# One kernel, first stage split into two passes over the tiles

## The edit

The first stage is split in two loops over the tiles. The first loop takes the norms, transposes, left and right products, planes, right sums and inputs of all ten tiles; transposed norms of all tiles are kept in SBUF. The second loop takes value, key and query products and the values-by-keys sum, and after each tile but the first it adds one group of the sums of tiles 0 to 2 (first group, second group, rest). The chunk bounds are computed ahead of the first norm instead of behind the first tile. Key norms, the bias split and most of the centring of the expert queries' weights move from the first stage and the prologue to the second loop; denominators, mixed projection and the first projections come after it. Loads are reordered: edge bounds lead on another queue, inputs and the first two weights come ahead of the other three, expert weights are loaded in five transfers with counters of their own, and queries and right sums are spilled from two buffers each. The expert stage's iterations are as before, except that right sums and queries are loaded in the other order. The diff is cut to its core.

```diff
@@ tiles
-        R = arena[0:T, 5120:10240].rearrange("p (t d) -> p t d", d=D)
-        qT = arena[:, 10240:15240].rearrange("p (n w) -> p n w", n=NT)
+        xnT = arena[:, 5120:10120].rearrange("p (n k t) -> p n k t", n=NT, k=KC)
+        hT = arena[:, 10120:15120].rearrange("p (n k t) -> p n k t", n=NT, k=KC)
...
+        Rb = (side[0:T, 1536:2048], res[:, :])
+        qb = (yT[:, :, :].rearrange("p k t -> p (k t)"), GT[:, :, :].rearrange("p k t -> p (k t)"))
...
@@ sync: transfers
+            load_x(0, 1, x0_loaded)
+            sp.dma_start(WlT, w_first[:, 0, :, :]).then_inc(first_loaded[0], 16)
+            load_x(1, 2, x1_loaded)
+            load_x(2, 3, x2_loaded)
+            sp.dma_start(WrT, w_first[:, 1, :, :]).then_inc(first_loaded[1], 16)
+            load_x(3, NT, x_loaded)
             sp.dma_start(ecol[:, 0:NC], dst_cols).then_inc(ecol_loaded, 16)
             sp.dma_start(icol[:, 0:NC], src_cols).then_inc(ecol_loaded, 16)
+            sp.dma_start(WvT, w_first[:, 3, :, :]).then_inc(first_loaded[3], 16)
+            sp.dma_start(WkT[:, :, :], w_first[:, 2, :, :]).then_inc(first_loaded[2], 16)
+            sp.dma_start(WqryT, w_first[:, 4, :, :]).then_inc(first_loaded[4], 16)
             sp.dma_start(projT[:, :, :], w_proj).then_inc(proj_loaded, 16)
+            sp.dma_start(wbig[:, 2, :, :], w_ffn[:, 2, :, :]).then_inc(ffn_loaded[2], 16)
+
+            for i in range(NT):
+                u = i % 2
+                sp.wait_ge(p_low, i + 1)
+                sp.dma_start(planes[i * T:i * T + T, :], parts[:, u, :, :].rearrange("p s c -> p (s c)"))\
+                    .then_inc(plane_stored[u], 16)
+                sp.wait_ge(r_out, i + 1)
+                sp.dma_start(R_kept[i * T:i * T + T, :], Rb[u]).then_inc(R_spilled[u], 16)
+                sp.wait_ge(xs_ready, i + 1)
+                sp.dma_start(x_kept[i * T:i * T + T, :], xs[:, i, :]).then_inc(x_spilled, 16)
...
+            for g in range(2):
+                sp.dma_start(wbig[:, g, :, :], w_ffn[:, g, :, :]).then_inc(ffn_loaded[g], 16)
+            for u in range(2):
+                sp.wait_ge(R_spilled[u], 16 * (NT // 2))
+            sp.wait_ge(x_spilled, 16 * NT)
+            load_rows(0)
...
+            for i in range(NT):
+                sp.wait_ge(q_out, i + 1)
+                sp.dma_start(q_kept[i, :, :], qb[i % 2]).then_inc(q_spilled[i % 2], 16)
+                if i in (4, 7):
+                    load_rows((i - 1) // 3)
+            sp.wait_ge(qry_ps, NT)
+            for g in (3, 4):
+                sp.dma_start(wbig[:, g, :, :], w_ffn[:, g, :, :]).then_inc(ffn_loaded[g], 16)
+            for u in range(2):
+                sp.wait_ge(q_spilled[u], 16 * (NT // 2))
+            load_queries(0)
+            sp.dma_start(up[:, :, :], e_up[0:512, :].rearrange("(j p) d -> p j d", p=128)).then_inc(up_loaded, 16)
+            load_queries(1)
...
@@ scalar
+            transposed(0)
+            for i in range(NT):
+                u = i % 2
+                act.wait_ge(p_ps, i + 1)
+                if i >= 2:
+                    act.wait_ge(plane_stored[u], 16 * (i // 2))
+                nc.scalar.activation(parts[:, u, 0, :], ps[0:T, 2 + 2 * u, :], ACT.Copy).then_inc(p_high, 1)
+                if i + 1 < NT:
+                    transposed(i + 1)
                 act.wait_ge(p_out, i + 1)
                 nc.scalar.activation(parts[:, u, 1, :], rest, ACT.Copy).then_inc(p_middle, 1)
+
+            def sums_out_first(m):
+                act.wait_ge(agg_ready, m + 1)
+                act.wait_ge(mean_out, m + 1)
+                nc.scalar.activation(gnn, ps[0:T, 7, :], ACT.Copy)
+                nc.scalar.activation(cnt[:, 0:1], degree_first, ACT.Copy).then_inc(agg_out, 1)
+
+            act.wait_ge(xs_ready, NT)
+            for i in range(NT):
+                u = i % 2
+                if i in (4, 7):
+                    sums_out_first((i - 4) // 3)
+                act.wait_ge(kv_done, i)
+                act.wait_ge(v_ps, i + 1)
+                nc.scalar.activation(vS, ps[0:T, 2, :], ACT.Copy).then_inc(v_out, 1)
+                act.wait_ge(k_ps, i + 1)
                 nc.scalar.activation(kS, ps[0:T, 4, :], ACT.Relu).then_inc(k_out, 1)
+                act.wait_ge(qry_ps, i + 1)
+                if i >= 2:
+                    act.wait_ge(q_spilled[u], 16 * (i // 2))
+                nc.scalar.activation(qb[u], ps[:, 3, 0:4 * T], ACT.Relu).then_inc(q_out, 1)
+            sums_out_first(2)
...
@@ vector
...
+            chunk_ends()
+            chunk_windows()
+            dve.wait_ge(x0_loaded, 32)
+            deviation(0, 0, xs[:, 0, :])
+            first_norm(0)
+            second_norm(0)
+            group_bounds()
+            dve.wait_ge(x1_loaded, 32)
+            deviation(1, 0, xs[:, 1, :])
+            transposed(0)
+            first_norm(1)
+            second_norm(1)
+            dve.wait_ge(x2_loaded, 32)
+            deviation(2, 0, xs[:, 2, :])
+            for i in range(NT):
+                u = i % 2
                 dve.wait_ge(p_high, i + 1)
                 dve.wait_ge(p_low, i)
+                nc.vector.tensor_tensor(rest, ps[0:T, 2 + 2 * u, :], parts[:, u, 0, :], ALU.subtract).then_inc(p_out, 1)
+                if i + 2 < NT:
+                    first_norm(i + 2)
+                if i + 1 < NT:
+                    transposed(i + 1)
                 dve.wait_ge(p_middle, i + 1)
                 nc.vector.tensor_tensor(parts[:, u, 2, :], rest, parts[:, u, 1, :], ALU.subtract).then_inc(p_low, 1)
+                if i + 2 < NT:
+                    second_norm(i + 2)
+                if i + 3 < NT:
+                    if i == 0:
+                        dve.wait_ge(x_loaded, 32)
+                    deviation(i + 3, 0, xs[:, i + 3, :])
+                dve.wait_ge(r_ps, i + 1)
+                if i >= 2:
+                    dve.wait_ge(R_spilled[u], 16 * (i // 2))
+                nc.vector.tensor_tensor(Rb[u], ps[0:T, 3 + 2 * u, :], bl_bc, ALU.add).then_inc(r_out, 1)
...
+                onehots(0)
+                center_weights(2, need, done)
+                center_weights(0, need, done)
+                center_weights(1, need, done)
+                dve.wait_ge(keys_tr, 1)
+                nc.vector.tensor_copy(knT[:, :, :], ps[:, 0, :].rearrange("p (f e) -> p f e", f=2)).then_inc(knT_ready, 1)
+                expert_constants()
                 onehots(1)
+                add_neighbours(0, need, done, x1[:, 0, :])
+                onehots(2)
+                add_neighbours(1, need, done, x1[:, 1, :])
...
+
+                dve.wait_ge(kv_closed, 1)
+                nc.vector.tensor_copy(ksum[:, :], ps[:, 6, 0:4]).then_inc(attn_ready, 1)
+                dve.wait_ge(attn_ready, 1)
+                nc.vector.tensor_tensor(Kb[:, :, :], ksum[:, :].unsqueeze(2).to_broadcast([128, 4, 128]),
+                                        bmask[:, :].unsqueeze(1).to_broadcast([128, 4, 128]), ALU.mult)\
+                    .then_inc(attn_ready, 1)
+                nc.vector.tensor_tensor(Mb[:, :, :], ps[:, 5, :].rearrange("p (g c) -> p g c", g=4),
+                                        bmask[:, :].unsqueeze(1).to_broadcast([128, 4, 128]), ALU.mult)\
+                    .then_inc(attn_ready, 1)
+                add_neighbours(2, need, done, x1[:, 2, :])
                 attend(0, need, done)
                 sum_up(0, need, done)
+                norm_x1(0, True)
+                center_weights(3, need, done)
                 attend(1, need, done)
                 sum_up(1, need, done)
                 attend(2, need, done)
...
@@ tensor
+            transposes(0)
+            pe.wait_ge(window_ready, 1)
+            for n in range(2):
+                last = nc.tensor.transpose(ps[0:1, 6, NT * n:NT * n + NT], window[:, n:n + 1], ident[0:NT, 0:NT])
+            last.then_inc(window_tr, 1)
+            for i in range(NT):
+                u = i % 2
                 pe.wait_ge(first_loaded[0], 16)
-                product(2, hT[u], WlT)
-                pe.wait_ge(q_out, i + 1)
+                pe.wait_ge(hT_ready, i * 4 + 4)
+                if i >= 2:
+                    pe.wait_ge(p_out, i - 1)
+                product(2 + 2 * u, hT[:, i, :, :], WlT, p_ps)
+                if i + 1 < NT:
+                    transposes(i + 1)
                 pe.wait_ge(first_loaded[1], 16)
-                product(3, hT[u], WrT)
-                pe.wait_ge(xnT_ready, i + 2)
-                pe.wait_ge(k_out, i + 1)
+                if i >= 2:
+                    pe.wait_ge(r_out, i - 1)
+                product(3 + 2 * u, hT[:, i, :, :], WrT, r_ps)
...
+            pe.wait_ge(p_out, NT)
+            pe.wait_ge(r_out, NT)
+            pe.wait_ge(bounds_ready, 1)
+            nc.tensor.matmul(ps[:, 5, :], zero16[:, 0:128], zero16[:, :], start=True, stop=False)
+            nc.tensor.matmul(ps[:, 6, 0:4], zero16[:, 0:128], zero16[:, 0:4], start=True, stop=False)
+            for i in range(NT):
```

(217 more changed lines are left out.)

323 lines of the change are left out of this document (94 added, 229 removed).

## What the kernel has to compute

```python
xn = layernorm(x)
# graph layer
h = layernorm(xn) * gamma + beta
mean = segment_sum(h[src], dst, N) / max(count(dst), 1)
gnn = relu(mean @ W_l.T + b_l + h @ W_r.T) + xn
# linear attention, 16 heads of 32
q, k, v = relu(xn @ Wq.T), relu(xn @ Wk.T), xn @ Wv.T
vk = sum_n [v, 1](n, c) * k(n, d)
mix = ((q @ vk)[:-1] / ((q @ vk)[-1] + 1e-15)) @ proj.T + bias
x = x + gnn + mix
# experts: 8 heads of queries, top 16 of 256 keys twice, top 16 of the pairs
y = layernorm(x)
s0, s1 = scores of l2norm(layernorm(y @ Wq.T + bq) halves) against l2norm(keys0), l2norm(keys1)
w, fi = softmax(top16(pairs of top16(s0), top16(s1)))
out = x + sum over fi of gelu(y . down[fi]) * w * up[fi]
```

## Where the time went without the edit

| what | before |
|---|---|
| median of 3 runs (lowest to highest) | 1127.88 us (1127.37 to 1130.52) |
| the profiled execution's own time | 1129.19 us |
| its span | 1127.4 us |
| its mean granted TensorE clock | 0.868 |
| TensorE matmul busy | 933.8 us, 83% |
| VectorE busy | 777.6 us, 69% |
| GpSimd busy | 415.1 us, 37% |
| ScalarE busy | 313.7 us, 28% |
| software DMA queue (indirect gathers) | 70.79 MB, 20.0% of 16 engines |

### Profiler output for the unedited kernel

One profiled execution on the slowest core, in us unless ns is written; L12 is line 12 of the kernel. 1 busy time (PEld: TensorE's weight loads), 2 busy tenths in 40 slices (PEclk: granted clock), 3 DMA queues, 4 the chain that ended last, 5 costly groups with the idle time before them and its releaser, 6 DMA issues.

```text
span 1127.4 us, 15880 instructions
## 1 busy us (share of the span) xinstructions
PE 933.8 (83%) x4698; PEld 582.7 (52%) x4725; DVE 777.6 (69%) x2683; ACT 313.7 (28%) x633; POOL 415.1 (37%) x481
## 2 busy tenths in 40 slices
PE   3999999946667898997988989979889899793606
PEld 1556566521223645654665556556656566563405
DVE  3544333130283847898997987989979889989891
ACT  1121122100002453135242251252422515424020
POOL 4022112025565153445466355454563522312000
PEclk9989999977889998699798897998988889786656
DMA  7522121176766023322333343223333400000000
GB/s 242 158 82 72 41 72 51 56 282 216 231 213 219 1 74 95 112 94 84 112 118 121 105 124 112 94 85 112 118 118 101 132 1 10 1 10 1 10 0 10
DMA packets 29962, 109.66 MB, mean 97 GB/s; under 512 B 4003, under 2 KB 7447, under 8 KB 28479
## 3 DMA queue, kind: packets, MB, share of 16 engines
q0 software_dynamic: 14400, 70.79, 20.0%
q1 hardware_dynamic: 14539, 37.18, 10.1%
q10 hardware_dynamic: 948, 0.79, 0.3%
HBM read 94.65 MB, written 14.08 MB: 96 GB/s over the span
## 4 chain that ended last, share of the span: by engine, by line
PE 59%; issue 13%; DMA 9%; POOL 8%; DVE 5%; ACT 4%; POOLq 2%; SPq 0%; DVEq 0%; ACTq 0%
PE ps L1242 13%; PE ps L1337 10%; PE ps L1111 10%; DMA arena<-planes,islot 7%; POOL arena L375 5%; PE ps L1277 4%; PE ps L1222 4%; PE ps L1194 3%; PE ps L1345 3%; PE ps L1136 3%; PE ps L1286 1%; POOL side L423 1%; DMA arena<-in_x 1%; PE ps L1143 1%; PE ps L1266 1%
## 5 line engine op out<-in xcount | busy, mean ns | idle before, releaser
L375 POOL DMA_INDIRECT arena<-planes,islot x180 | 213.0, 1183 | 83.7 <-issue 49.0
L1242 PE MATMUL ps<-wbig,xnT 128*125 128x512 f32 x320 | 152.9, 622 | 5.4 <-ACT xnT L537 5.4
L1194 PE MATMUL ps<-arena 128*128 128x512 bf16 x513 | 140.3, 407 | 2.7 <-issue 1.2
L1337 PE MATMUL ps<-arena 128*128 128x16 f16 (+1 forms) x1260 | 118.6, 243 | 18.2 <-issue 10.3
L1337 PEld LDWEIGHTS ps<-arena 128*128 128x128 f16 x1260 | 118.3, 231 | 23.5 <-issue 15.3
L1277 PE MATMUL ps<-knT,side 128*125 128x256 f32 x320 | 90.5, 433 | 28.9 <-ACT side L558 28.9
L1242 PEld LDWEIGHTS ps<-wbig,xnT 128*125 128x125 f32 x320 | 61.5, 198 | 78.0 <-issue 69.8
L332 POOL TENSOR_TENSOR rs<-rs,minus_half 125x2 f32<-125x2 f32 (+1 forms) x60 | 44.9, 749 | 133.8 <-DVE rs L702 111.9
L1277 PEld LDWEIGHTS ps<-knT,side 128*125 128x125 f32 x320 | 66.6, 214 | 47.6 <-ACT side L558 31.2
L411 POOL TENSOR_TENSOR side<-side 128x500 f32<-128x500 f32 x40 | 42.5, 1062 | 123.7 <-ACT side L558 123.1
L568 ACT ACTIVATE arena<-ps 125x512 f32<-125x512 f32 x80 | 46.9, 598 | 112.9 <-PE ps L1277 112.9
(11 more groups left out here) (215 smaller groups left out, 1624.0 us busy)
## 6 DMA issues: line engine op xcount, KB each, us to landing
wbig<-in_w_first SPq DMA_DIRECT2D x5, 1024.0 KB, 15.2
wbig<-in_w_ffn SPq DMA_DIRECT2D x5, 1024.0 KB, 13.6
planes<-arena SPq DMA_DIRECT2D x10, 375.0 KB
arena<-planes,islot POOLq DMA_INDIRECT x180, 4.8
R_kept<-arena SPq DMA_DIRECT2D x10, 250.0 KB
x_kept<-arena SPq DMA_DIRECT2D x10, 250.0 KB
q_kept<-arena SPq DMA_DIRECT2D x10, 250.0 KB
arena<-q_kept SPq DMA_DIRECT2D x10, 250.0 KB, 5.5
```

The source lines that it names most:

```text
L375: nc.gpsimd.indirect_dma_start(rows[:, u, :], None, planes[:, :], bass.IndirectOffsetOnAxis(ap=islot[:, s, u:u + 1], axis=0)).then_inc(row ...
L1194: last = nc.tensor.matmul(ps[:, 7, :], d_ap, rows[:, u, D * j:D * j + D], start=False, stop=False, skip_group_check=True)
L1242: nc.tensor.matmul(ps[0:T, j % 2, :], yT[:, k, :], WqT[:, j, k, :], start=(k == 0), stop=False)
L1337: last = nc.tensor.matmul(ps[:, 5 + q // 32, 16 * (q % 32):16 * (q % 32) + 8 * a], Lh_flat[:, q::64], Hh[:, part, :, 0:a, q].rearrange("p ...
```

## A guess before measuring

TensorE was taken to bound the first 354 us, first full, then waiting for gathers. First expert queries at 311 us instead of 354, less 3 us, gave 40 us gained: 1088 us, range 1070 to 1108.

## Measured

The kernel now needs 5.1% less time.

The changed kernel takes 1071.36 us (median of 4 runs, 1068.69 to 1074.83) against 1129.02 us for the kernel before in the same comparisons: the ratio is 0.9491, with a 95% interval of 0.9459 to 0.9523. That is 57.7 us less. The profiled execution has a span of 1066.9 us and a mean granted TensorE clock of 0.883 (0.868 before).

What follows compares the result with a forecast made beforehand.

Steps and rivals of the forecast that it cites:

- pass one: First loop over the tiles: starts at about 25 us and takes 8.5 us a tile, 85 us for ten.
- pass two: Second loop over the tiles: 121.5 us of products, 47 us of sums, some 6 us of waits; ends at 285 us.
- The tail behind pass two: Serial steps from query load to transposes, hidden by gathers before: about 26 us, first expert queries at 311 us.
- What comes back in the expert stage: Expert stage: 3 us given back for projections that follow later; the stage itself unchanged.
- The strongest way to slower: Sums of three tiles: nine groups each still wait out their refill, 120 us stay, about 1145 us; slower 0.07.

## Review

### Why the prediction was right in its direction and 17 us off in size

The main cause of the gain is the overlap of gathers with products. With the sums of the first three tiles put back behind the second loop, and all else of the change kept, the kernel takes 1123.2 us instead of 1071.4: 51.9 of the 57.7 us are gone. In its trace the nine groups of sums take 93.4 us, where inside the loop they take about 40.5: 52.9 us more, which is about the whole loss. The prediction gave this cause (the value, key and query products fill the time in which TensorE waited for gathered rows), and the trace shows it: from 105 to 268 us TensorE is busy 161.28 of 163 us at a granted clock of 1.00, and no wait for rows is left, where there had been 38.7 us of such waits and a clock of 0.81 between the first stage and the expert stage.

The rest is about the size of what the chunk bounds give. With them alone moved to the front of the kernel before, it takes 6.0 us less (0.9937, interval 0.9914 to 0.9959). The kernel with two passes and early bounds but without the overlap is 0.9942 of before (0.9918 to 0.9967). The two agree within their intervals, some 3 us to either side each, so the split into two passes shows no gain of its own in the time; it is what lets the gathers begin early. In the two traces the split does reach the first expert queries sooner, at 340.3 us against 347.6 with the bounds alone, and both take some 781 us from there on; the medians show nothing of it, and what takes it back is open. No run has the split without the early bounds.

1088 us was predicted, with a range of 1070 to 1108, and 1071.4 was measured, 1.4 us above the lower end. Three of the four terms were put too dear and one too cheap by 2.3 us, so little cancelled out. Term by term, with pass one for the first loop over the tiles and pass two for the second:

- Pass one was put at 8.5 us a tile from a start at 25 us, to end at 110 us. It takes 7.72 us a tile, which is TensorE's own work (two products of 3.44 us and two rows of transposes of 0.43), and pass two begins at 105.6 us: 4.4 us less. The pace alone would have given more: the first product starts at 22.2 us, and some 6 us go to waits, most of them in the first three tiles, and to a slower first product.
- Pass two was put at 175 us: 121.5 for products, 47 for the sums, 6 for waits. This is the step that failed most. It takes 162 us (105.6 to 267.6). A chunk costs 0.67 us in all; the 0.2 us added for its count is not there, as the one-column product lies within that step. Nine groups are 9 x 4.5 = 40.5 us, and the waits for rows are zero: 13 us less. The 0.67 us is the price of a chunk at full clock, taken without a word on whether the clock would hold; it held, at 1.00.
- The tail behind pass two was put at 26 us and takes 20.7: 5.3 us less. The load of the first queries, 6.5 us from its issue to the first denominators, lay for 3.2 us under the last group of sums; where the rest of the difference comes from is open.
- What comes back in the expert stage was put at 3 us and is 5.3 between the two profiled executions (778.6 against 773.3 us from the first expert queries to the end). With the chunk bounds alone moved, which leaves that stage as it was, it takes 781.3 us, so this term is within what executions differ by.

Together that is 4.4 + 13 + 5.3 - 2.3 = 20.4 us, against 40 predicted and 60.5 found between the two profiled spans.

The strongest way to slower was that six row slots, refilled only as TensorE releases them, would keep it waiting in each of nine groups. A refill does take time: with all sums behind the loop a group takes 11.1 us where its own products take 4.5. But a step of pass two is 16.7 us long, so the refill fits with some 5 us to spare, and TensorE's waits show none for it. The room is not large: with two groups after each of four tiles, and the same work, the kernel takes 1099.5 us, 28.2 more, of which 13.8 are waits for rows; the rest is mainly TensorE's longer busy time at a granted clock of 0.96, and the load of the first queries, which lies bare. GpSimd's timeline in the changed kernel shows one refill, from the first gather (held by TensorE's release) over the last gather to the next group's index copy, which waited for a landing:

```profile
132.45 1.05 POOL L388 DMA_INDIRECT arena<-planes,islot  x1 [7.44 <-PE ps L1179]
...
140.99 0.95 POOL L388 DMA_INDIRECT arena<-planes,islot  x1 [0.30 <-issue]
145.88 0.19 POOL L383 COPY islot<-arena 128x6 uint32 x1 [3.94 <-DMA arena<-planes,islot]
```

The next group starts at 147.7 us, and its last chunk is needed at about 151. Here lies the lesson on the size: the pace of a refill (11.3 us) had been there to read in the kernel before, from the end of the first group to the end of the last, and with it that a step of 16 to 17 us covers a refill without the 6 us of waits that the sum allowed for.

What part of the 51.9 us is waiting and what part the lower clock is not separated by a run. A slower product costs nothing where the next rows are still on their way when it ends, so the waits and the longer products of one trace do not say what either would be worth alone.

### What to carry to other kernels

When an engine waits for gathers that are paced by its own releases of a few slots, look for work that needs none of the gathered data, and lay one group between two pieces of it, each piece longer than the refill of one group. Read the refill's pace from the first group's end to the last group's end, without the latency ahead of the first. A reordering that only makes the early start possible need bring nothing by itself, as here within a few microseconds, so test the overlap alone by moving it back.

### What the runs showed of the hardware

In these traces TensorE's clock goes with how full it is kept. In the run with all sums behind the loop, the chain shows the three wide products of one chunk at 1.30 us after a wait for rows of 4.59 us and, a little later in the series, at 0.68 us, the lower level (1.2 GHz) and the full one (2.4 GHz):

```profile
284.55 1.30 PE ps L1178 x3
285.86 1.30 PE ps L1178 x3
287.16 1.30 PE ps L1178 x3
...
289.51 0.68 PE ps L1178 x3
```

In that run the clock is 1.00 in pass two and 0.77 while the groups wait for rows. The Trainium skill, page "TensorE: Matmul & The Clock Gate", section "HAM oscillation — how this bites in real kernels", tells of a product loop whose wait for each next load is longer than its products in between, and which drops to the lower clock at every one. The traces here agree in kind: 0.81 before and 0.77 with the sums put back, against 1.00 interleaved.

VectorE's scaling of 125x512 values takes 0.55 us by itself and 1.48 us where GpSimd's addition runs at the same time. One line alone, the first norm's 769, shows both over its ten tiles: 0.54 us at the shortest and 1.48 at the longest, which starts at 24.54 us beside an addition of GpSimd from 24.48 us on. The timeline of VectorE in the changed kernel, a first norm and a second norm:

```profile
15.48 0.55 DVE L769 TENSOR_SCALAR arena<-arena,mv,rs 125x512 f32<-125x512 f32 x1 [3.39 <-POOL rs L350]
...
17.84 1.48 DVE L778 TENSOR_SCALAR arena<-arena,mv,rs 125x512 f32<-125x512 f32 x1 [0.68 <-POOL rs L350]
```

And GpSimd's addition beside the second one, in GpSimd's timeline of the same kernel:

```profile
17.76 1.27 POOL L363 TENSOR_TENSOR arena<-arena 125x512 f32<-125x512 f32 x1
```

The Trainium skill, page "SBUF — State Buffer", section "SBUF: two separate sides", says that VectorE in a two-port mode and GpSimd take their shared ports in turns, each for a whole instruction. The traces agree in kind: the second scaling ends after the addition (19.32 against 19.03 us), though its 1.48 us are less than the 1.27 and 0.55 us together, GpSimd's spans in a profile are rough, and no row shows which mode VectorE was in. It cost the even part of pass one nothing, as its period of 7.72 us is TensorE's own work.
